# Score maxima from a block-diagonal Q by two heads, with the operand loads spread over two DMA queues

**Profile.** One profiled execution on the slowest core, in us unless ns is written; L12 is line 12 of the kernel. 1 busy time (PEld: TensorE's weight loads), 2 busy tenths in 40 slices (PEclk: granted clock), 3 DMA queues, 4 the chain that ended last, 5 costly groups with the idle time before them and its releaser, 6 DMA issues.

```text
span 619.7 us, 19904 instructions
## 1 busy us (share of the span) xinstructions
PE 482.5 (78%) x7206; PEld 379.3 (61%) x7206; DVE 387.8 (63%) x940; ACT 315.0 (51%) x536; POOL 298.5 (48%) x294
## 2 busy tenths in 40 slices
PE   3999996349869988888779869878798786987640
PEld 2545552237758777677668758767686664976540
DVE  3688775779977987688667876876586511222120
ACT  4677772206656665465555555655465573433300
POOL 5588885400003843352351542547757740565562
PEclk9999998558998999799898998997798998999985
DMA  5577778733343354344254255255454332878855
GB/s 169 157 202 207 210 222 179 207 83 80 87 82 90 78 140 123 86 121 117 57 148 119 56 131 138 59 139 138 99 137 101 94 97 65 199 162 184 210 91 148
DMA packets 149635, 80.77 MB, mean 130 GB/s; under 512 B 66033, under 2 KB 136387, under 8 KB 149268
## 3 DMA queue, kind: packets, MB, share of 16 engines
q1 hardware_dynamic: 140888, 75.88, 47.0%
q0 software_dynamic: 8704, 4.32, 5.1%
HBM read 52.12 MB, written 30.08 MB: 133 GB/s over the span
## 4 chain that ended last, share of the span: by engine, by line
SPq 27%; DMA 24%; issue 16%; PE 12%; POOL 11%; DVE 6%; ACT 2%; POOLq 1%; ACTq 0%; DVEq 0%
SPq L399 15%; DMA sum_rows<-xn,meta_i 10%; DMA maxima<-mxt 7%; SPq L393 4%; POOL shared L1097 4%; PE PS L609 4%; DVE mx L1007 3%; POOL parts L1100 3%; PE PS L555 2%; PE PS L587 2%; SPq L384 2%; POOL slot_rows L1160 2%; SPq L387 2%; DMA kb<-kown 2%; PE PS L584 1%
## 5 line engine op out<-in xcount | busy, mean ns | idle before, releaser
L1007 DVE TENSOR_REDUCE mx<-PS 128x4 f32<-128x1024 f32 (+7 forms) x256 | 185.1, 752 | 74.7 <-PE PS L557 73.0
L1160 POOL DMA_INDIRECT slot_rows<-stages x128 | 126.4, 987 | 43.0 <-issue 41.6
L555 PE MATMUL PS<-kr,qbd 96*128 96x224 f16 (+6 forms) x896 | 114.7, 228 | 23.7 <-DVE mx L1007 12.1
L584 PE MATMUL PS<-qm,kb 128*128 128x64 f16 x768 | 97.9, 200 | 32.8 <-DMA qm<-maxima 28.1
L557 PE MATMUL PS<-kr,qbd 128*128 128x32 f16 x1024 | 107.0, 185 | 1.4 <-issue 0.9
L778 ACT ACTIVATE shared<-PS 128x1024 f32<-128x1024 f32 x64 | 65.5, 1023 | 83.0 <-PE PS L584 82.9
L1107 POOL TENSOR_TENSOR shared<-shared,b_all 128x512 f32<-128x512 f32 x16 | 20.3, 1268 | 175.8 <-DMA shared<-x 175.8
L555 PEld LDWEIGHTS PS<-kr,qbd 96*128 96x128 f16 x896 | 81.2, 104 | 36.9 <-DVE mx L1007 15.6
L788 ACT ACTIVATE shared<-PS 128x1024 f32<-128x1024 f32 x64 | 65.6, 1024 | 54.7 <-PE PS L599 53.3
L609 PE MATMUL PS<-shared,vp 128*32 128x256 f32 (+3 forms) x2048 | 92.5, 326 | 0.0
L584 PEld LDWEIGHTS PS<-qm,kb 128*128 128x128 f16 x768 | 66.1, 103 | 39.2 <-issue 31.5
(11 more groups left out here) (106 smaller groups left out, 739.9 us busy)
## 6 DMA issues: line engine op xcount, KB each, us to landing
qk_parts<-parts SPq DMA_DIRECT2D x32, 256.0 KB, 2.7
qb<-qk_parts SPq DMA_DIRECT2D x48, 128.0 KB, 2.5
kr<-qk_parts SPq DMA_DIRECT2D x48, 128.0 KB, 2.8
qm<-qk_parts SPq DMA_DIRECT2D x96, 64.0 KB
kb<-qk_parts SPq DMA_DIRECT2D x192, 32.0 KB
stages<-xd SPq DMA_DIRECT2D x16, 268.0 KB, 3.8
x_in<-x SPq DMA_DIRECT2D x16, 256.0 KB, 3.2
xd<-xn SPq DMA_DIRECT2D x16, 256.0 KB, 3.3
```

The lines of the kernel that those rows point to most:

```text
L555: nc.tensor.matmul(view[:, g, 0:CH * i], qbd[b_][0:KR_ROWS, g, i].rearrange("p h q -> p (h q)"), kr[v][0:KR_ROWS, b_, g, 0:CH * i], start= ...
L584: ins = nc.tensor.matmul(dst[:, 0:KQ], kb[b_][:, pr, c].rearrange("p s k -> p (s k)"), qm[b_][:, pr, q0:q0 + KQ], start=True, stop=True)
L1007: nc.vector.reduce_max(mx[:, b_, :, i], view[:, :, 0:CH * (i + 1)], AX).then_inc(mx_done, 1)
L1160: nc.gpsimd.indirect_dma_start(slot_dram, bass.IndirectOffsetOnAxis(ap=stage[v].bitcast(I32)[:, t, ROW + c:ROW + c + 1], axis=0), stage[v] ...
```

**Starting point.**

| what | value |
|---|---|
| median of 3 runs | 622.88 us (619.17 to 623.29) |
| profiled execution, its own time | 621.49 us |
| span of the profile | 619.7 us |
| TensorE busy, share of the span | 482.5 us, 78% |
| VectorE | 387.8 us, 63% |
| ScalarE | 315.0 us, 51% |
| GpSimd | 298.5 us, 48% |
| DMA | 80.77 MB in 149,635 packets, of which 66,033 are under 512 B |

**Computes.**

```python
xn = _layernorm(x)                                  # x: 32 x 256 x 128, f32
q, k, v = split(xn @ Wqkv.T + bqkv)                 # 16 heads of 8
q = q * rope + _rotate(q) * (1.0 - rope)
k = k * rope + _rotate(k) * (1.0 - rope)
att = softmax(where(causal, q @ k.T / sqrt(8), -inf))
attn = (att @ v) @ Wproj.T + bproj
# FFN: router picks 2 of 8 experts for each token, capacity 64 in each of 8 groups
ffn = combine(gelu(dispatch(xn) @ wi) @ wo)
out = x + attn + ffn
```

**Modification.** The maxima are now computed from a Q that is block-diagonal over two heads x 64 queries (`qbd`, rows of 3 terms), against plain K rows (`kpl`), in seven tasks for each sequence in place of eight. `qbd` is filled by 12 DMAs for each pair on SyncE, in place of the load of `qb` and four VectorE operations for each sequence. Each pair's `kb` loads (12 DMAs) move to ScalarE's queue, between its activations. The store of the parts writes six slots in place of four (two of them twice), so that the three terms of Q and of K lie one behind another and `kpl` and `qm` load in one DMA each. The wait for the maxima's store no longer directly follows it in SyncE's stream: `qbd` loads stand between. `qbd` and `kpl` are also zeroed by GpSimd at the start and get pattern rows by DMA.

```diff
-        qk_dram = nc.dram_tensor("qk_parts", (PAIRS, 2, 4, P, T), F16, kind="Internal").ap()
-        m_dram = nc.dram_tensor("maxima", (2, 2, P, CH), F16, kind="Internal").ap()
+        qk_dram = nc.dram_tensor("qk_parts", (PAIRS, 2, SLOTS_QK, P, T), F16, kind="Internal").ap()
+        m_dram = nc.dram_tensor("maxima", (2, CH, 4, CH), F16, kind="Internal").ap()
...
-        qb = [sb(f"qb{i}", [P, 2, G, T], F16) for i in range(2)]
-        kr = [sb(f"kr{i}", [P, 2, G, T], F16) for i in range(2)]
+        qbd = [sb(f"qbd{i}", [P, HP, NKQ, 2, KQ], F16) for i in range(2)]
+        kpl = [sb(f"kpl{i}", [P, HP, T], F16) for i in range(2)]
         qm = [sb(f"qm{i}", [P, HP, T], F16) for i in range(2)]
         kb = [sb(f"kb{i}", [P, HP, NKQ, 2, KQ], F16) for i in range(2)]
-        qbd = [sb(f"qbd{i}", [P, G, NCH, HG, CH], F16) for i in range(2)]
-        mx = sb("mx", [P, 2, G, NCH])
-        mx16 = sb("mx16", [P, 2, G * NCH], F16)
+        mx = sb("mx", [P, 2, HP, NKQ])
...
-        def task_view(t):
-
-            b_, c = divmod(t, NCH)
-            i = NCH - 1 - c // 2 if c % 2 == 0 else NCH // 2 - 1 - c // 2
-            if i >= NCH // 2:
-                return b_, i, bank(3, 2).rearrange("p (g t) -> p g t", g=G)
-            return b_, i, bank(5).rearrange("p (g t) -> p g t", g=G)
+        def max_tile(t):
+
+            if t % 2 == 0:
+                chunk, pairs = (3, 2)[t // 4], range(t % 4 * 2, t % 4 * 2 + 4)
+                view = bank(3, 2).rearrange("p (h t) -> p h t", h=4)
+            else:
+                chunk, pairs = ((1, range(0, 4)), (1, range(4, 8)), (0, range(0, 8)))[t // 2]
+                view = bank(5).rearrange("p (h t) -> p h t", h=len(pairs))
+            return chunk, pairs, view
+
+        def block_weights(tile, rows, pr, c):
+
+            return tile[0:rows, pr, c].rearrange("p s k -> p (s k)")
+
+        def plain_columns(tile, rows, pr, c0, c1):
+
+            return tile[0:rows, pr, KQ * c0:KQ * c1]
+
+        Q, K = 0, TERMS
+
+        def plain_rows(pair, b_, first):
+
+            return qk_dram[pair, b_, first:first + TERMS].rearrange("x (r h) t -> (x r) (h t)", h=HP) if isinstance(pair, int) else \
+                qk_dram[bass.ds(pair, 1), b_, first:first + TERMS].rearrange("a x (r h) t -> (a x r) (h t)", h=HP)
+
+        def head_rows(pair, b_, slot, s):
+
+            half = slice(P // 2 * s, P // 2 * s + P // 2)
+            return qk_dram[pair, b_, slot, half].rearrange("(r h) (c k) -> r (h c) k", h=HP, c=NKQ) if isinstance(pair, int) else \
+                qk_dram[bass.ds(pair, 1), b_, slot, half].rearrange("a (r h) (c k) -> r (a h c) k", h=HP, c=NKQ)
+
+        def load_blocks(eng, tile, pair, b_, first, which, loaded):
+
+            for term, s in which:
+                r0 = 2 * DH * term + DH * s
+                dst = tile[b_][r0:r0 + DH, :, :, s, :].rearrange("r h c k -> r (h c) k")
+                eng.dma_start(dst, head_rows(pair, b_, first + term, s)).then_inc(loaded[b_], 16)
+
+        blocks = [(term, s) for term in range(TERMS) for s in range(2)]
...
-                        sp.dma_start(qk_dram[bass.ds(n - 3, 1), b_].rearrange("a x p t -> p (a x) t"),
-                                     parts[v][:, :, b_ * T:(b_ + 1) * T]).then_inc(parts_stored[v], 16)
+                        part = parts[v][:, :, b_ * T:(b_ + 1) * T]
+                        dst = qk_dram[bass.ds(n - 3, 1), b_].rearrange("a x p t -> p (a x) t")
+                        sp.dma_start(dst[:, 1:5, :], part).then_inc(parts_stored[v], 16)
+                        sp.dma_start(dst[:, 0:6:5, :], part[:, 0:4:2, :]).then_inc(parts_stored[v], 16)
...
-            sp.wait_ge(kb_zero, 4)
+            sp.wait_ge(op_zero, 8)
             for i in range(2):
-                sp.dma_start(kr[i][KR_ROWS:P].rearrange("p b g t -> p (b g t)"), a["kmask"]).then_inc(s_init, 16)
-                sp.dma_start(qbd[i][KR_ROWS:P].rearrange("p g i h q -> p (g i h q)"), a["qhot"]).then_inc(s_init, 16)
-                sp.dma_start(qm[i][P - KQ:P].rearrange("p h t -> p (h t)"), a["qlate"]).then_inc(s_init, 16)
+                sp.dma_start(kpl[i][P - KQ:P].rearrange("p h t -> p (h t)"), a["kpick"][:, 0:HP * T]).then_inc(s_init, 16)
+                sp.dma_start(qbd[i][P - KQ:P].rearrange("p h c s k -> p (h c s k)"), a["qlate"]).then_inc(s_init, 16)
+                sp.dma_start(qm[i][P - KQ:P].rearrange("p h t -> p (h t)"), a["qlate"][:, 0:HP * T]).then_inc(s_init, 16)
                 sp.dma_start(kb[i][P - KQ:P].rearrange("p h c s k -> p (h c s k)"), a["kpick"]).then_inc(s_init, 16)
                 sp.dma_start(kb[i][PR_ROWS:PR_ROWS + 2].rearrange("p h c s k -> p (h c s k)"), a["kown"]).then_inc(s_init, 16)
 
-            def part_rows(pair, part):
-
-                return qk_dram[pair, :, part].rearrange("b (r g) t -> r b (g t)", g=G) if isinstance(pair, int) else \
-                    qk_dram[bass.ds(pair, 1), :, part].rearrange("a b (r g) t -> r (a b) (g t)", g=G)
-
-            def pair_rows(pair, b_, part):
-
-                return qk_dram[pair, b_, part].rearrange("(r h) t -> r (h t)", h=HP) if isinstance(pair, int) else \
-                    qk_dram[bass.ds(pair, 1), b_, part].rearrange("a (r h) t -> r (a h t)", h=HP)
-
-            Q_HI, Q_LO, K_HI, K_LO = range(4)
-
-            def load_max_operands(n, v):
-                for term, part in enumerate((Q_HI, Q_HI, Q_LO)):
-                    dst = qb[v][32 * term:32 * term + 32].rearrange("r b g t -> r b (g t)")
-                    sp.dma_start(dst, part_rows(n, part)).then_inc(qb_loaded[v], 16)
-                for term, part in enumerate((K_HI, K_LO, K_HI)):
-                    dst = kr[v][32 * term:32 * term + 32].rearrange("r b g t -> r b (g t)")
-                    sp.dma_start(dst, part_rows(n, part)).then_inc(kr_loaded[v], 16)
-
-            def load_main_operands(n, b_):
-                for term, part in enumerate((Q_HI, Q_HI, Q_LO)):
-                    r0 = 2 * DH * term
-                    dst = qm[b_][r0:r0 + 2 * DH].rearrange("r h t -> r (h t)")
-                    sp.dma_start(dst, pair_rows(n, b_, part)).then_inc(qm_loaded[b_], 16)
-                for term, part in enumerate((K_HI, K_LO, K_HI)):
-                    for s in range(2):
-                        r0 = 2 * DH * term + DH * s
-                        dst = kb[b_][r0:r0 + DH, :, :, s, :].rearrange("r h c k -> r (h c) k")
-                        src = pair_rows(n, b_, part)[DH * s:DH * s + DH].rearrange("r (e k) -> r e k", k=KQ)
-                        sp.dma_start(dst, src).then_inc(kb_loaded[b_], 16)
-
             sp.wait_ge(s_init, 16 * 10)
             norm(15, 1, 7)
-            sp.wait_ge(parts_stored[0], 32)
-            load_max_operands(0, 0)
+            sp.wait_ge(parts_stored[0], 64)
+            for b_ in range(2):
+                sp.dma_start(kpl[b_][0:PR_ROWS].rearrange("p h t -> p (h t)"), plain_rows(0, b_, K)).then_inc(kpl_loaded[b_], 16)
+                load_blocks(sp, qbd, 0, b_, Q, blocks, qbd_loaded)
             norm(16, 0, 8)
-            sp.wait_ge(parts_stored[1], 32)
-            load_max_operands(1, 1)
+            for b_ in range(2):
+                sp.dma_start(qm[b_][0:PR_ROWS].rearrange("p h t -> p (h t)"), plain_rows(0, b_, Q)).then_inc(qm_loaded[b_], 16)
+                load_blocks(sp, kb, 0, b_, K, blocks, kb_loaded)
             norm(17, 1, 8)
-            for b_ in range(2):
-                load_main_operands(0, b_)
             norm(18, 0, 9)
-            sp.wait_ge(parts_stored[0], 32 * PAIRS // 2)
-            sp.wait_ge(parts_stored[1], 32 * PAIRS // 2)
+            sp.wait_ge(parts_stored[0], 64 * PAIRS // 2)
+            sp.wait_ge(parts_stored[1], 64 * PAIRS // 2)
 
             def attend(n, u, h):
                 w = 1 - u
-                if within(n, 0, PAIRS - 2):
-                    hold(sp, qbd_done, 8 * (n + 1), seen_sp)
-                    hold(sp, mx_ps, 16 * (n + 1), seen_sp)
-                    load_max_operands(n + 2, u)
-                if within(n, 0, PAIRS):
-                    need(sp, sum_stored[u], 16 * h)
-                    sp.dma_start(x_res[u], pair_of(x_v, n)).then_inc(xres_in[u], 16)
-                for pair, v, hp in sent_beside(n, u, h):
-                    if isinstance(n, int) and pair == 0:
-                        sp.wait_ge(routed, 1)
-                    need(sp, scattered[v], 128 * hp)
-                    sp.dma_start(stage[v], xd[:, bass.ds(pair * TP, TP), :]).then_inc(stage_in[v], 16)
                 for b_ in range(2):
-                    if within(n, 0, PAIRS - 1):
-                        need(sp, s_ps, 3 * (STEPS * n + 2 * b_ + 2))
-                        load_main_operands(n + 1, b_)
+                    refill = within(n, -1, PAIRS - 2)
+                    if refill:
+                        hold(sp, mx_ps, TASKS * (2 * (n + 1) + b_ + 1), seen_sp)
```

(159 more changed lines are left out.)

41 lines of the change are left out of this document (17 added, 24 removed).

**Predicted.** The prediction took SyncE's queue order to bound the attended pairs, with TensorE setting the pace after the change. From 622.9 us, 22 less for 16 pairs and 6 more before them gave 607 us, range 590 to 632.

**Effect.** Slower: a run takes 8.8% more time than it did.

The changed kernel takes 674.7 us (670.6 to 677.8, 4 runs) against 621.4 us before (619.2 to 623.3): a ratio of 1.0879, 95% interval 1.0829 to 1.0930. It is slower by 53 us, outside the forecast range.

The account below looks back on a forecast made before the run.

Parts of the forecast that it names:

- 22 us less for the 16 pairs: Attended pairs: at 19.5 to 20 us a pair in place of roughly 21, 16 pairs give back about 22 us.
- 6 us more at the start: Before the pairs: about 4 us for larger first-stage stores, 2 us for more pattern rows and twelve small Q loads.
- SyncE's order of issuing bounds the attended pairs, and the change relieves it: Attended pairs: K loads are 44% of the chain, the maxima's store wait 22%; SyncE's stream falls to about 15 us.
- TensorE then sets the pace, 19.5 to 20 us a pair: Attended pairs: TensorE, busy 42.1 of 50 us, has 18 us of work a pair; remaining waits make 19.5 to 20.
- The clock: Attended pairs: TensorE's clock was noted as 0.93; the forecast gave no time for a change in it.
- The first stage loses 4 us to the larger stores, and the way into the pairs 2 us: First stage stores half as much again, about 4 us; pattern rows and twelve Q loads before the first maxima, 2 us.
- The strongest way to the other side: issuing on ScalarE stops ScalarE: Attended pairs: 12 us of ScalarE work plus 9 us issuing; pairs 22 us or more, about 640 us; slower: chance 0.20.
- The other way, two queues taking turns at making descriptors: K and Q loads on two queues: if they took turns at descriptors, the time would stay near 622 us.

**Why the prediction was wrong.**

The forecast was 607 us from 622.9; measured were 674.7 against 621.4. **The main cause: the change has two DMA queues fill block-diagonal operands at the same time, in loads of 128-byte packets that each write 8 neighbouring rows of on-chip memory; these loads slow each other down, and loads that the change doesn't touch land late with them.** The packets go from 13.0 to 21.1 ns on average, the load of x lands after 7.6 us in place of 3.5, and a pair takes 25.5 us in place of 23.3. The packets are slow only where both hold, neighbouring rows and two queues. With every second row written, the same queues and the same reads, the kernel took 622.5 us; it also had a smaller exponent, which alone left it at 678.0 us. With all small loads on SyncE's queue a packet took 13.3 ns and the load of x landed after 3.0 us, though SyncE's issuing then made it 687.6 us. That each load runs on only 8 of the 16 DMA engines isn't enough for the loss: at 622.5 us they still did. With the loads spread over 16 rows for two of three terms it took 609.9 us.

Where the forecast had 22 us less for the 16 pairs and 6 us more at the start, the profiles show 35.4 us more for the pairs, 14.6 us more up to the first exponential, and 3.1 us more behind the pairs.

The prediction, step by step:

1. *SyncE's order of issuing bounds the attended pairs, and the change relieves it.* Right. The waits of SyncE's queue in the changed kernel between 250 and 500 us (total us, times, longest):

```profile
SPq L124 <- PE PS L561: 26.9, 9, 5.9
SPq L418 <- PE PS L561: 13.3, 5, 4.8
```

   SyncE now waits for TensorE to finish the maxima, 40.2 us in 250. The kernel before waited for TensorE for 1.9 us in all, and for the store of the maxima for 40.1 us, between 200 and 450 us:

```profile
SPq L439 <- DMA maxima<-mxt: 40.1, 21, 2.9
...
SPq L393 <- PE PS L599: 1.7, 4, 0.6
```

   In the changed kernel the wait for this store is down to 7.6 us in 250. With the K loads put back on SyncE the kernel took 687.6 us, and SyncE's issuing was 59% of the chain.

2. *TensorE then sets the pace, 19.5 to 20 us a pair.* This is the step that failed: loads that land late hold TensorE back. The sum has no term for a later landing, and gives no reason for leaving it out. It did not ask what 24 small loads a pair from two queues do to each other: at one load per 0.7 us the kernel before never had two of them under way from two queues. Where the collision was removed, the step came true in kind: with two of three terms loaded by 16 rows, the chain was TensorE's own work and a pair took 21.9 us. The level was misread: a pair took 23.3 us before, not 21, by the first and last exponentials (372.5 us for 16), so TensorE's 42.1 of 50 us are 19.6 us of work a pair and not 18, and 19.5 us a pair left no room for a wait. The gain of a pair, 1.4 us, is what the forecast had counted (22 us for 16 pairs). VectorE's wait for the late load of x goes the same way: 44.9 us between 250 and 450 us, and 7.0 us with every second row written. There x is issued at the same late place in SyncE's stream, so the place alone costs little.

3. *The clock.* It was left out of the sum. After a wait for a load, TensorE was granted 0.57 in the next 8 us; between 350 and 400 us the granted clock was 0.90 in place of 0.93, and 1.00 with two of three terms loaded by 16 rows. The lag of the loads costs twice: for the same 7078 matmuls TensorE was busy 504.4 us in the changed kernel and 474.3 us with two of three terms by 16 rows.

4. *The first stage loses 4 us to the larger stores, and the way into the pairs 2 us.* In the first stage itself the larger stores cost less than that: the last projection starts 0.7 us later. But the way into the pairs costs far more: the first exponential starts 14.6 us later. This is a mis-sized term of its own and not the collision: with two of three terms by 16 rows the first exponential still starts at 151.5 us, 13.4 us later than before the change. The chains show it, before:

```profile
94.08 9.60 DMA kb<-kown
103.70 0.43 SPq L343
...
130.84 2.95 DMA qk_parts<-parts
133.85 1.43 DMA maxima<-mxt
```

   and after:

```profile
96.85 13.30 DMA kb<-kown
110.17 0.43 SPq L369
...
142.53 2.79 DMA qk_parts<-parts
...
146.51 2.90 DMA maxima<-mxt
...
150.51 3.21 DMA qbd<-qk_parts
```

   The pattern loads (3.1 MB in place of 2.3; the last of them goes into two rows) hold SyncE for 13.3 us in place of 9.6 and end 6.5 us later. From there to the last store of the parts SyncE needs 32.4 us (110.17 to 142.53) in place of 27.1. It is the stores: their sixteen issues hold it for 10.5 us, where eight held it for 4.6, while the operand loads take less (28 in 19.5 us in place of 30 in 20.7). The rest, 3 us, is the wait for the maxima and for `qbd` behind. With the patterns loaded early the first exponential came 8.7 us earlier in the profiled execution, but the whole time, 670.9 us (660.4 to 676.2), was not clearly better: this part is supported by the traces and not settled by a time.

5. *The strongest way to the other side: issuing on ScalarE stops ScalarE.* The kernel did get slower, but for another reason; that this way named the right side is luck. Activations did start later behind issues (25.1 us of idle time ahead of the second exponential in place of 3.8), but ScalarE's wait ahead of the third one fell from 54.7 to 34.2 us: it took place in time that ScalarE had. Taking the loads off ScalarE made the kernel 13 us slower, and with ScalarE issuing the same number of loads by 16 rows for two of three terms it took 609.9 us. The other way, two queues taking turns at making descriptors, isn't seen either: the median issue of a small load took 676 ns on SyncE before, and 688 on SyncE and 687 on ScalarE after.

What each factor is worth, from runs that keep number, bytes and packets of the small loads: adjacent rows read and written, 674.7 us; every second row on both sides, 629.5; on the written side alone, 622.5 (its interval overlaps the one before); on the read side alone, 653.3; 16 rows at a time and so 16 engines, 606.6 with the third term left out of the products, 609.9 with 16 rows for two thirds and all of it computed. The last step widens both the engines (8 to 16) and the rows reached (16 to 32), and no run parts the two. Nor does a run tell two queues as such from two loads under way at once, for none issues faster from one queue. Why adjacent rows collide is not shown by any run. The Trainium skill offers a mechanism ("SBUF — State Buffer", section "Door 1: The DMA port swizzle"): four neighbouring rows share one of 16 ports, so 8 neighbouring rows reach 2 ports and 8 rows out of 16 reach 4. The measurements agree in direction: slow packets vanish when the rows are spread, and appear only with two queues.

**What to carry to other kernels.**

A load that is cheap while one queue issues it every 0.7 us is not so when a second queue issues the like beside it: before a load is moved to another queue, count for each load how many DMA engines it uses and how many separate rows it writes, and look at the landing times of the loads that don't change. It pays to try a layout in which a small load writes rows that aren't neighbours; here another order of the operand rows, made in the weights, turned a loss of 53 us into one of 8 (629.5 against 621.4 us), and 16 rows at a time for two of three terms into a gain of 10 (ratio 0.9835). That the small loads use only 8 of 16 engines was the suspect that looked best; with that left as it was, and the rows reordered, 45 of the 53 us were gone. And where SyncE's stream sets the start of a stage, count what the change puts in front of its first operands: here the pattern loads ended 6.5 us later, and sixteen store issues in place of eight took 6 us more.

**What the runs showed of the hardware that was not expected.**

- Loads with 8 rows of 128-byte pieces used 8 DMA engines (32 packets to each completion write); with 16 rows, 16 engines (16 packets).
- Two queues loading such pieces into 8 neighbouring rows each: 21.1 ns for a packet of 128 bytes on average and 126 ns at the 99th percentile; one queue with the same loads 13.3 and 25 ns; two queues writing every second row 13.7 and 31 ns.
- Half of the DMA engines can lag the other half: one load of 128 packets had its halves 4.4 us apart, and all that waits for the whole of it waits for the slower half.
- Reading every second 4 KB row of DRAM in place of neighbouring ones gave back about 24 us with the writes unchanged; the cause stays open.
